# Wide cross-attention: context products one head group later, half-width pairs in the low pass, and four matmuls on constants in a wait

### What does this kernel compute?

```python
q = (x @ Wq).reshape(b, n, h, d).transpose(0, 2, 1, 3)          # h = 16 heads, d = 64
k = (context @ Wk).reshape(b, -1, h, d).transpose(0, 2, 1, 3)
v = (context @ Wv).reshape(b, -1, h, d).transpose(0, 2, 1, 3)
sim = jnp.einsum('bhid,bhjd->bhij', q, k) * scale
attn = jax.nn.softmax(sim, axis=-1)
out = jnp.einsum('bhij,bhjd->bhid', attn, v)
out = out.transpose(0, 2, 1, 3).reshape(b, n, h * d)
return out @ Wo + bo
```

### Which lines change?

- Context products: `attend_high(g)` moves from step 2g + 5 to 2g + 7, `attend_low(g)` from 2g + 6 to 2g + 8; ACT's `attended`, PE's `heads` and DVE's copy of it move by two steps as well; `attend_high(29)`, `attend_low(29)` and `heads(6)` fall behind the loop or into its last step. `keys` for head groups 2 to 7 move four steps later.
- `attend_low`: the `z2` products use only the 64 high columns of each tile, as half-width matmuls on one half of the output partitions each; one of a tile of the first four and one of the last four stand next to each other, and all of them stand ahead of the `z1` products. The product of the low context part with the low weights, which `z2` had included, is no longer computed.
- Buffers and waits: group 30 is fetched into the first half of the two split-key slots (it waits for score 55) and group 31 into `xn_both`; `load(o)` stands behind block 61; `release(2)` stands behind group 30's products.
- `self16(0)`: `keep_clock(4, 4)` between `turn(0)` and `ready(0, 2, 2)`.

```diff
             if g == 0:
                 return wv(8192, 2, 1024)
-            place = g % 3 if g < 30 else g - 29
+            u = "L1x_" if k == 0 else "L2x_"
+            if g == 30:
+                n = UIDX[u + "s1"] % NSLOT
+                return ring[:, n:n + 2, 0:1024]
+            place = g % 3 if g < 30 else 1
...
-            return 3 + 2 * j if hh == 1 else 8 * (hh - 1) + 2 * j
+            return 3 + 2 * j if hh == 1 else 8 * hh - 4 + 2 * j
...
-                if g >= 4:
-                    sp.wait_ge(xa_Z, 2 * (32 * k + g - (3 if g < 30 else 2)) + 2)
+                if g == 30:
+                    sp.wait_ge(xa_S, 64 * k + 56)
+                elif g >= 4:
+                    sp.wait_ge(xa_Z, 2 * (32 * k + g - 3) + 2)
...
-                    if t == 59:
+                    if t == 61:
                         sp.wait_ge(xa_Z, 2 * (32 * k + 27) + 2)
                         load(n)
...
-                for s in range(70):
+                for s in range(72):
...
-                    if s >= 7 and s % 2 == 1:
-                        attended((s - 7) // 2)
+                    if s >= 9 and s % 2 == 1:
+                        attended((s - 9) // 2)
...
-                    if s >= 15 and s % 8 == 7:
-                        heads(s // 8 - 1)
+                    if s >= 17 and s % 8 == 1:
+                        heads(s // 8 - 2)
+                heads(6)
...
                 def attend_low(g):
                     b = g % 8
-                    z1, z2 = bank(4 + g % 2, 256), bank(4 + g % 2, 256, at=256)
+                    z1 = bank(4 + g % 2, 256)
+                    for n in range(GROUP):
+                        for e in range(2):
+                            kt = b * KT + GROUP * e + n
+                            _, l_ = turned_weights(k, g, GROUP * e + n)
+                            PE.matmul(bank(4 + g % 2, 256, rows=half(e), at=256), CN[:, kt, 128 + D2 * e:128 + D2 * e + D2],
+                                      l_, start=False, stop=n == GROUP - 1, skip_group_check=True)
                     for n in range(KT):
                         kt = b * KT + n
                         hi = 0 if n < 4 else 256
                         _, l_ = turned_weights(k, g, n)
-                        PE.matmul(z1, CN[:, kt, hi:hi + 128], l_, start=False, stop=n == KT - 1)
-                        ins = PE.matmul(z2, CN[:, kt, 128:256], l_, start=False, stop=n == KT - 1,
-                                        skip_group_check=True)
+                        ins = PE.matmul(z1, CN[:, kt, hi:hi + 128], l_, start=False, stop=n == KT - 1)
                     ins.then_inc(xa_Z, 1)
...
-                    if s >= 5 and s % 2 == 1:
-                        attend_high((s - 5) // 2)
-                    if s >= 6 and s % 2 == 0:
-                        attend_low((s - 6) // 2)
+                    if s >= 7 and s % 2 == 1:
+                        attend_high((s - 7) // 2)
+                    if s >= 8 and s % 2 == 0:
+                        attend_low((s - 8) // 2)
...
-                    if s >= 14 and s % 8 == 6:
-                        if s == 14:
+                    if s >= 16 and s % 8 == 0:
+                        if s == 16:
                             loaded(f"{L}_v")
-                        heads(s // 8 - 1)
-                pe.wait_ge(xa_S, 64 * k + 64)
-                release(2)
+                        heads(s // 8 - 2)
+                attend_high(29)
+                attend_low(29)
                 loaded(f"{L}_o")
...
                 attend_high(30)
                 attend_low(30)
+                pe.wait_ge(xa_Z, 64 * k + 62)
+                release(2)
                 pe.wait_ge(xa_exp, 64 * k + 64)
...
                     project(0, 1, 2, wq, 1)
                     turn(0)
+                    keep_clock(4, 4)
                     ready(0, 2, 2)
                     scores(2)
```

More of the change, by code:

```diff
@@ L357, in turned_buffer @@
                 return wv(8192, 2, 1024)
-            place = g % 3 if g < 30 else g - 29
+            u = "L1x_" if k == 0 else "L2x_"
[3 more added lines that the diff above has]
+            place = g % 3 if g < 30 else 1
             if place == 1:
                 return xn_both[:, :].rearrange("p (j m) -> p j m", j=2)
-            u = "L1x_" if k == 0 else "L2x_"
             return unit(u + ("q" if place == 2 else "o"), 0, 2, 1024)
```

### What does the profiler show before the change?

The page is one execution under the profiler, slowest core; times in us unless marked ns, Lnnn a source line. Parts: engine busy times, 40 slices in busy tenths (PEclk is TensorE's granted clock), DMA queues, the critical chain, the costliest instruction groups (busy, mean ns, idle before and its releaser), DMA issues.

```text
span 1339.2 us, 22687 instructions
## 1 busy us (share of the span) xinstructions
PE 1257.0 (94%) x9152; PEld 848.8 (63%) x9152; DVE 919.4 (69%) x1693; ACT 617.0 (46%) x916; POOL 66.9 (5%) x88
## 2 busy tenths in 40 slices
PE   6888899899999999989898999999999999999897
PEld 4556596455555665768684466566655768998375
DVE  6756612788888988635535989888888357882556
ACT  6612311566566656413213666666665124652233
POOL 0000001000000000010001000000000001240100
PEclk9988999999999999999999999999999999999999
DMA  7210164366666667750210676767677724655000
GB/s 240 111 64 1 64 252 157 95 202 224 203 201 226 205 215 224 225 209 1 99 64 32 190 219 207 221 203 223 208 208 236 244 108 172 271 208 198 0 2 16
DMA packets 106072, 215.87 MB, mean 161 GB/s; under 512 B 10864, under 2 KB 76528, under 8 KB 98544
## 3 DMA queue, kind: packets, MB, share of 16 engines
q1 hardware_dynamic: 104816, 206.03, 47.2%
q0 software_dynamic: 1152, 8.39, 1.7%
HBM read 146.74 MB, written 67.63 MB: 160 GB/s over the span
## 4 chain that ended last, share of the span: by engine, by line
PE 64%; DVE 21%; DMA 7%; ACT 3%; issue 2%; POOL 2%; SPq 1%; DVEq 0%; POOLq 0%; ACTq 0%
PE ps L238 20%; PE ps L1903 4%; PE ps L1916 3%; PE ps L1904 3%; PE ps L1883 3%; PE ps L1905 3%; PE ps L1917 3%; PE ps L1884 3%; PE ps L1885 3%; PE ps L1886 3%; DMA ring<-blocks 2%; PE ps L1889 2%; PE ps L1847 2%; DMA blocks<-wk 2%; DMA xn_both<-blocks 2%
## 5 line engine op out<-in xcount | busy, mean ns | idle before, releaser
L634 ACT ACTIVATE wk<-ps,wk 128x1024 f32<-128x1024 f32 x128 | 142.8, 1116 | 191.8 <-DVE wk L1113 191.8
L1113 DVE TENSOR_REDUCE wk<-ps 128x1 f32<-128x1024 f32 x128 | 155.7, 1216 | 88.1 <-PE ps L1889 88.1
L643 ACT ACTIVATE wk<-wk 128x1024 f16<-128x1024 f32 x128 | 184.9, 1445 | 56.0 <-DVE wk L1120 51.5
L1126 DVE SCALAR_TENSOR_TENSOR wk<-wk 128x1024 f16<-128x1024 f32 x128 | 179.6, 1403 | 1.2 <-ACT wk L643 1.2
L1131 DVE STREAM_TRANSPOSE wk<-wk 128x1024 f32<-128x1024 f32 x128 | 156.9, 1226 | 0.1
L238 PE MATMUL ps<-wk,ring 128*128 128x128 f32 (+4 forms) x920 | 122.4, 290 | 5.1 <-DVE wk L1330 1.8
L238 PEld LDWEIGHTS ps<-wk,ring 128*128 128x128 f32 (+1 forms) x920 | 109.6, 193 | 14.1 <-issue 5.0
L238 PE MATMUL ps<-ring,wk 128*128 128x256 f32 (+2 forms) x456 | 99.7, 373 | 4.0 <-DVE wk L1273 1.4
L1883 PE MATMUL ps<-ctx_T,ring 128*128 128x512 f16 x256 | 97.2, 380 | 3.6 <-DVE ring L1109 3.0
L1886 PE MATMUL ps<-ctx_T,ring 128*128 128x512 f16 x256 | 96.9, 379 | 0.0
L1885 PE MATMUL ps<-ctx_T,ring 128*128 128x512 f16 x256 | 96.9, 379 | 0.0
(11 more groups left out here) (343 smaller groups left out, 2144.6 us busy)
## 6 DMA issues: line engine op xcount, KB each, us to landing
blocks<-wk SPq DMA_DIRECT2D x512, 128.0 KB, 3.4
ring<-blocks SPq DMA_DIRECT2D x40, 1024.0 KB, 5.6
ring<-units SPq DMA_DIRECT2D x34, 1024.0 KB, 6.3
xn_both<-blocks SPq DMA_DIRECT2D x22, 1024.0 KB, 5.5
ring<-experts SPq DMA_DIRECT2D x16, 1024.0 KB, 6.3
ring<-context SPq DMA_DIRECT2D x16, 384.0 KB, 3.9
wk<-context SPq DMA_DIRECT2D x16, 384.0 KB, 5.2
wk<-blocks SPq DMA_DIRECT2D x2, 1024.0 KB, 5.0
```

Of the source, the lines that this page charges most:

```text
L634: ACTE.activation(blocks, bank(2 * (t % 2), 2, 4, 128), ACT.Exp, bias=WNM[:, t % 4:t % 4 + 1], accum_out=WRS[:, t % 4:t % 4 + 1]).then_inc ...
L643: ACTE.activation(weight_halves(t)[0], WXP[:, t % 2, :], ACT.Identity, scale=WRI[:, t % 4:t % 4 + 1]).then_inc(xa_PH, 1)
L1113: DVE.tensor_reduce(WNM[:, t % 4:t % 4 + 1], bank(2 * (t % 2), 1024), X, ALU.max, negate=True).then_inc(xa_max, 1)
L1126: DVE.scalar_tensor_tensor(low, WXP[:, t % 2, :], WRI[:, t % 4:t % 4 + 1], high, ALU.mult, ALU.subtract).then_inc(xa_PL, 1)
```

### How long did it take before?

| what | value |
|---|---|
| median of 3 runs | 1347.96 us (1343.58 to 1350.49) |
| profiled execution, its own time | 1341.01 us |
| its span, first to last instruction | 1339.2 us |
| PE busy, share of the span | 1257.0 us, 94% |
| DVE busy | 919.4 us, 69% |
| ACT busy | 617.0 us, 46% |
| mean granted clock of PE | 0.989 |

### Faster or slower?

Faster: a run takes 1.1% less time than it did.

| what | before | after |
|---|---|---|
| median of the runs | 1349.02 us (4 runs, 1343.58 to 1350.49) | 1332.94 us (4 runs, 1329.01 to 1335.57) |
| ratio, 95% interval | | 0.9886 [0.9846, 0.9926] |
| profiled execution, its own time | 1341.01 us | 1331.04 us |
| its span | 1339.2 us | 1329.2 us |
| first wide layer | 348.04 us | 339.49 us |

The change makes the kernel 1.1% faster, 16 us; the forecast was 1324 us, 24 us faster. A wide layer is measured here from its first scores to the first matmul on constants behind its output projection. Of the 10.0 us between the two profiled executions, 13.1 come from the two layers (8.55 and 4.55); between the layers 2.8 are lost, the rest of the program moves by 0.3.

The account below looks back on a forecast made before the run. PE was taken to set the pace, DVE near behind. Terms -21.6 - 6.3 + 1.8 + 3.4 + 4.0 + 0.6 - 4.0 = -22.1 gave 1318.9 (profiled) or 1325.9 (median); forecast 1324 us, range 1310 to 1341.

Parts of the forecast that it names:

- The low pass: `attend_low` in both wide layers: half-width products run in pairs, 1.45 us instead of 1.80, saving 21.6 us.
- The rival of weight loads that set the pace: In `attend_low`, a pair's two loads run serially and uncovered, 0.33 us a pair: sum +33.6 us, slower; chance 0.09.
- The waits on blocks: PE's waits for turned weights ahead of high passes, behind the fill, go in both wide layers: -6.3 us.
- The fill: Start of each wide layer: PE idles 4.0 us ahead of step 5's key product, +1.8 us net for both.
- the clock behind it: After the idle at each wide layer's start, PE's clock falls once a layer: +3.4 us, bounds 0 and twice that.
- The wait for `o`: End of each wide layer: `load(o)` leaves two steps later, a new 2 us wait each, +4.0 us, bounds 0 and 8.
- `release` and what stands ahead of the first `out`: `release(2)` comes behind low pass 30 and a wait for PE's own result: +0.6 us.
- The moves of `keys`, `heads`, their ACT and DVE halves: In the wide layers, a step stays between writer and reader: costs nothing, at worst 0.6 us once in eight steps.
- The constants: Four matmuls in the 0.88 us wait ahead of `scores(2)` in layer 1 hold the clock: -4.0 us, bounds -4.7 and +0.1.

Follow-up runs that it names:

- pairs alone: The kernel before with only the new `attend_low`, nothing one group later and no constants: 1338.45 us, ratio 0.993 [0.991, 0.9949].
- the shift alone: The changed kernel with the old `attend_low` of 16 full matmuls, later order, buffers and constants kept: 1347.95 us, ratio 1.0004.
- the three edits: Changed kernel with key product (1,1) at step 6, `load(o)` behind block 60, ACT's context copy ahead of `weights_high`: 1317.89 us, ratio 0.98.
- two edits: Changed kernel with `load(o)` behind block 60 and ACT's context copy ahead of `weights_high`, key product (1,1) left at step 5: 1320.98 us, 0.9816.
- all on one half: Changed kernel with all eight half-width products of `attend_low` on the same output half: 1351.99 us, against 1343.99 for the kernel before.

### Why the prediction came out as it did

The sign and the range were right, the size was two thirds. By its own steps:

- **The low pass, -21.6: right.** 0.57 + 0.90 = 1.47 us against 1.45 forecast; 0.33 saved in 28 groups and 0.23 in 4 make -20.3 for both layers. The rival of weight loads that set the pace (0.33 a pair) is out: a pair took 0.14 with what the change of shape adds. The pairs on different halves are the cause (0.57 against 1.00). The Trainium skill's rule, in TensorEngine Tiling (Array Packing), section Restrictions, that column tiling turns the fast weight load off is neither shown nor refuted by this. If it holds here, its price doesn't show, as the estimate had it.
- **The waits on blocks, -6.3: right.** None is left, and SP's wait for the later low pass cost nothing, as forecast. That the shift and the pairs need each other, the prediction didn't say: 0.993 for pairs alone, 1.0004 for the shift alone, 0.9886 for both.
- **The fill, +1.8, and the clock behind it, +3.4: right in place and size.** The wait is 3.99 us, the clock behind it 0.59 and 0.68, which is 1.65 + 1.43 = 3.1 us of PE's time by the run that holds it. That the wait could be won back the step didn't say, and the runs don't show it: moving the key product, with the end mended, gave the layers only 0.6 and 0.2 us, though high pass 0 came 2.5 sooner. PE then waits for `exp` and `keys_low`, because DVE has no gap there and the split of the second key product comes a step later.
- **The wait for `o`, +4.0: right,** 1.74 + 1.55 = 3.3. `release` and what stands ahead of the first `out`: +0.6, as forecast.
- **"The moves of `keys`, `heads`, their ACT and DVE halves ... nothing, at worst the 0.6": the step that failed.** They cost 1.30 + 1.01 + 1.05 + 2.37 = 5.7 us. It counted the steps between writer and reader, and not what stands ahead of ACT's copy in ACT's own queue: `weights_high`, which waits for a store. That this is the cause is shown by the order of the rows above, and by the runs with the copy put ahead, in which these waits are gone.
- **The constants, -4.0: failed.** Without them the ratio is 0.9889, with them 0.9886, and the first wide layer starts no later. The starts (238.4 and 238.5 us on average) don't tell apart a microsecond or two; 4 are not there. With the three edits the run without the constants was 3.6 us slower, in intervals that overlap, so a smaller price stays possible. The step took one profile's low clock for a fixed cost of one wait. In most of the profiles the clock is low behind other waits of the layer instead.

The measured terms of the layers: -20.3 - 6.3 + 1.8 + 3.1 + 3.3 + 0.6 + 5.7, with 0.25 for a later key product, make -11.9, against -13.1 by the layers' durations. Of the forecast's -22.1, the constants (4.0), the waits ahead of `heads` (5.7) and the low pass (1.3) leave -11.1; the other terms were off by less than a microsecond each. The 2.8 us lost between the layers, which the profiled execution shows besides, no step had. There the granted clock of after is lower than before's from 620 to 660 and from 700 to 720 (0.91 against 1.00), in code that the change doesn't touch. Over the profiles the time between the layers goes with the clock, third from the end, whatever was changed (before, after, pairs alone, two edits):

```profile
584.95:724.51 139.56, 127.50 (x1016) 97.61 (x1016) 71.30 (x179) 31.32 (x62) 11.97 (x15) 0.99 0.17 62
576.77:719.12 142.35, 130.62 (x1015) 98.74 (x1015) 71.32 (x179) 31.39 (x62) 11.97 (x15) 0.96 0.17 61
584.70:722.54 137.84, 125.81 (x1016) 96.42 (x1016) 71.26 (x179) 31.31 (x62) 11.97 (x15) 1.00 0.17 63
572.38:716.43 144.05, 132.31 (x1016) 99.89 (x1016) 71.31 (x179) 31.39 (x62) 11.97 (x15) 0.95 0.16 60
```

With the change in, it was as short as 137.84 in another run (all on one half, clock 1.00). So the 2.8 us go with the clock of these two executions and are no cost of the change. Why the clock falls in one execution and not in another stays open; no experiment was made on it.

With the two waits at the end mended the layers are 334.68 and 334.52, together 23.2 us shorter than before. The forecast's terms for the layers with `o` in time come to -21.6 - 6.3 + 1.8 + 3.4 + 0.6 = -22.1, the same as its whole sum, because the wait for `o` and the constants cancel in it. So the gain was there; the waits ahead of `heads` and for `o` held five of it in each layer.

### What carries over to other kernels?

Where a step is moved, look at what stands ahead of its halves in each engine's own queue, DMA waits of the instructions there included, and not only at the distance from writer to reader. Where one wait stands behind another, mending one can show nothing or a loss, here with a lower clock behind the wait that was left, so they are to be mended and timed together. And a step that is moved out of a wait takes along what depends on it: here the 4-us wait of the fill turned into 4.7 us of others, behind a DVE that had no gap left. So read the busy time of the engines that the moved step depends on, in the same stretch, first.

### What did the runs show of the hardware that was not expected?

- Half-width f16 matmuls on the two output halves overlap also when four on one half are followed by four on the other: 0.59 us for eight, 0.57 when they alternate, 1.00 on one half. In the trace they start two at a time in either order.
- A low clock in layer 1 came and went with the same code around it: full from 98 to 102 both with the four constants and without them, and 0.50 there from 98.7 in the profile of before.
- In the fill, 14 matmuls on constants held the clock at 1.00 over a wait that otherwise was followed by 0.59; in layer 1, four over a wait of 0.88 us made no difference that the start of the next layer shows.
- The time between the wide layers, in the same code, was 137.84 us at a mean granted clock of 1.00 and 144.05 at 0.95.
